# Inputs laid out as SBUF holds them, norm weights beside the key weights, and another order for the first key products

### What does this kernel compute?

```python
x = x + tanh(g_xattn) * attention(ctx, layernorm(x))
#   kv = [LN1(ctx); LN2(latents)] @ Wkv      487 x 256 @ 256 x 2048
#   q  = LN2(latents) @ Wq                   112 x 256 @ 256 x 1024
#   16 heads of 64, softmax, then @ Wo       112 x 1024 @ 1024 x 256
x = x + tanh(g_ffn) * ffn(layernorm(x))
#   gate = softmax(xf @ gate_w.T), the best 2 of 4 experts, weights normalised
#   expert(t) = (silu(t @ g.T) * (t @ u.T)) @ d.T    hidden width 688
#   plus one shared expert of the same shape
```

### What does the change do?

It does four things. Every input but the context lies in memory as SBUF holds it, so that each partition's part of a transfer is one run. The key and the value weights come in two transfers of 512 columns each, and the first of them also carries the norm weights and gates, 64 columns. An expert comes in two transfers, not four, and Wo in two, not one. And the first four key tiles take the rounded weights first, then the weights' rests, then the values' rests; the dummy products after the first turn are 3, not 4.

```diff
-WARM = (17, 4)
+WARM = (17, 3)
+LINE = 64
...
-        small = sb(life, "small", [P, 4 * C + 2])
...
+        HALF_W = C * HALF
+        KV_AT = [[0, HALF_W + LINE], [2 * HALF_W + LINE, 3 * HALF_W + LINE]]
+        small = raw0[:, HALF_W:HALF_W + LINE]
...
-            def load_kv(k, part, done):
-                width = INNER // len(done)
-                cols = slice(part * width, (part + 1) * width)
-                sp.dma_start(wkv_raw[:, k, :, cols],
-                             Wkv[:, k * INNER:(k + 1) * INNER][:, cols]
-                             .rearrange("(c p) n -> p c n", p=P)).then_inc(done[part], 16)
+            def load_kv(k, half, done):
+                first = KV_AT[k][half]
+                end = first + HALF_W + (LINE if (k, half) == (0, 0) else 0)
+                sp.dma_start(raw0[:, first:end], Wkv[:, first:end]).then_inc(done[half], 16)
 
             load_ctx(0, 0, SR - ODD)
-            sp.dma_start(x1[:, :, :], x.rearrange("b l d -> l b d")).then_inc(x_in, 16)
+            sp.dma_start(x1[:, :, :], x).then_inc(x_in, 16)
             load_kv(0, 0, wk_in)
             load_kv(0, 1, wk_in)
             load_ctx(1, 0, SR - ODD)
             load_ctx(1, SR - ODD, SR)
-            load_kv(0, 2, wk_in)
-            load_kv(0, 3, wk_in)
-            sp.dma_start(wq[:, :, :], Wq.rearrange("(c p) n -> p c n", p=P)).then_inc(wq_in, 16)
+            sp.dma_start(wq[:, :, :], Wq).then_inc(wq_in, 16)
             load_kv(1, 0, wv_in)
             load_kv(1, 1, wv_in)
...
             def load_expert(e):
                 raw = raws[e]
...
+                for cols in slice(0, GUW), slice(GUW, FW):
+                    sp.dma_start(raw[:, cols], experts[e, :, cols]).then_inc(expert_in[e], 16)
...
             def keys_with_hi(b, j):
...
-                    pe.wait_ge(wk_lo, j // 2 + 1)
+                    pe.wait_ge(wk_hi, j // 2 + 1)
...
                 for c in range(C):
-                    for w in wkv_h, wkv_l:
-                        pe.matmul(k_bank(b, j)[:, 0:KW], w[:, 0, c, j * P:(j + 1) * P],
-                                  kv_h[:, c, b, :], start=(c == 0 and w is wkv_h), stop=False)
+                    pe.matmul(k_bank(b, j)[:, 0:KW], wkv_h[:, 0, c, j * P:(j + 1) * P],
+                              kv_h[:, c, b, :], start=(c == 0), stop=False)
+
+            def keys_with_rests(b, j):
+                if b == 0 and j % 2 == 0:
+                    pe.wait_ge(wk_lo, j // 2 + 1)
+                for c in range(C):
+                    pe.matmul(k_bank(b, j)[:, 0:KW], wkv_l[:, 0, c, j * P:(j + 1) * P],
+                              kv_h[:, c, b, :], start=False, stop=False)
...
-            for j in range(3):
+            for j in range(HP):
                 keys_with_hi(0, j)
-            for j in range(3):
+            for j in range(HP):
+                keys_with_rests(0, j)
+            for j in range(HP):
                 keys_with_lo(0, j)
-            for j in range(3, PAIRS):
+            for j in range(HP, PAIRS):
                 project_k(0, j)
...
-            act.dma_start(small[:, :], small_in_all).then_inc(small_in, 16)
             act.wait_ge(const_set, 6)
             act.activation(unread[:, :], neghalf[:, 0:1], ACT.Exp)
-            act.wait_ge(small_in, 16)
+            act.wait_ge(wk_in[0], 16)
             act.activation(tgate[:, :], gates, ACT.Tanh).then_inc(tanh_done, 1)
-            kv_weights_hi(0, 0)
-            kv_weights_hi(0, 1)
+            kv_weights_hi(0, 0, 4)
+            kv_weights_hi(0, 1, 4)
...
                 if b == 0:
-                    dve.wait_ge(small_in, 16)
+                    dve.wait_ge(wk_in[0], 16)
```

More of the change, by code:

```diff
@@ L33, with flamingo_block @@
 TOKENS = 4
-WARM = (17, 4)
-def flamingo_block(nc, x, ctx_in, Wq, Wkv, Wo, small_in_all, gate_wT, gate_upT, downT, out):
-    B, L, D = x.shape
+WARM = (17, 3)
+LINE = 64
+def flamingo_block(nc, x, ctx_in, Wq, Wkv, Wo, gate_w, experts, out):
+    L, B, D = x.shape
     S = ctx_in.shape[1]
-    INNER = Wq.shape[1]
-    E1, IP, _ = downT.shape
-    E = E1 - 1
+    INNER = Wq.shape[2]
+    E = gate_w.shape[2]
+    E1 = E + 1
     C = D // P
@@ L53, in flamingo_block @@
     assert B == 2 and H == 2 * PAIRS and S % CT == 0 and KW - SK == 1 and C == 2 and INNER == 1024
-    MT = IP // P
-    REST = gate_upT.shape[2] - 2 * MT * P - 64
+    MT = 5
     M6 = MT + 1
-    assert MT == 5 and IP - MT * P == 64 and 0 < REST <= 64
+    REST = experts.shape[2] // C - M6 * D // C - 2 * MT * P - 64
+    assert 0 < REST <= 64
     ROWS = [slice(0, P)] * MT + [slice(64, 64 + REST)]
@@ L66, in flamingo_block @@
     FW = GUW + M6 * D
-    FULL = GUW + MT * D
+    assert experts.shape == (E1, P, FW)
     FIRST_SPLIT = 2
@@ L180, in flamingo_block, with wkv_raw, wo_raw @@
         wkv_l = wkv_lo[:, :].rearrange("p (k c n) -> p k c n", k=2, c=C)
-        wkv_raw = raw0[:, 0:2 * C * INNER].rearrange("p (k c n) -> p k c n", k=2, c=C)
-        wo_raw = raw0[:, 0:PAIRS * D].rearrange("p (j d) -> p j d", j=PAIRS)
+        HALF_W = C * HALF
+        KV_AT = [[0, HALF_W + LINE], [2 * HALF_W + LINE, 3 * HALF_W + LINE]]
+        assert 4 * HALF_W + LINE <= FW and HP * D == HALF_W
+        def wkv_raw(k, half):
+            return raw0[:, KV_AT[k][half]:KV_AT[k][half] + HALF_W].rearrange(
+                "p (c n) -> p c n", c=C)
+        def wo_raw(half):
+            return raw0[:, KV_AT[0][half]:KV_AT[0][half] + HALF_W].rearrange(
+                "p (j d) -> p j d", j=HP)
+        small = raw0[:, HALF_W:HALF_W + LINE]
         lnw = small[:, 0:4 * C].rearrange("p (w c) -> p w c", c=C)
@@ L191, in flamingo_block @@
         yb = [bank[2:4], bank[6:8]]
-        x_in, small_in, wq_in, wo_in, gw_in, out_done = map(sem, (
-            "x_in", "small_in", "wq_in", "wo_in", "gw_in", "out_done"))
+        x_in, wq_in, gw_in, out_done = map(sem, ("x_in", "wq_in", "gw_in", "out_done"))
+        wo_in = [sem(f"wo_in{i}") for i in range(2)]
         ctx_loaded = [sem(f"ctx_loaded{b}") for b in range(B)]
-        wk_in = [sem(f"wk_in{i}") for i in range(4)]
+        wk_in = [sem(f"wk_in{i}") for i in range(2)]
         wv_in = [sem(f"wv_in{i}") for i in range(2)]
@@ L329, in _ @@
             load_ctx(1, SR - ODD, SR)
-            load_kv(0, 2, wk_in)
-            load_kv(0, 3, wk_in)
-            sp.dma_start(wq[:, :, :], Wq.rearrange("(c p) n -> p c n", p=P)).then_inc(wq_in, 16)
+            sp.dma_start(wq[:, :, :], Wq).then_inc(wq_in, 16)
             load_kv(1, 0, wv_in)
             load_kv(1, 1, wv_in)
[L336 to L339, removed]
+            sp.wait_ge(wk_lo, 4)
+            for half in range(2):
+                sp.dma_start(wo_raw(half), Wo[:, half * HP:(half + 1) * HP, :]
+                             ).then_inc(wo_in[half], 16)
+            sp.dma_start(gw[:, :, :], gate_w).then_inc(gw_in, 16)
             def load_expert(e):
                 raw = raws[e]
[L343 to L351, removed]
+                for cols in slice(0, GUW), slice(GUW, FW):
+                    sp.dma_start(raw[:, cols], experts[e, :, cols]).then_inc(expert_in[e], 16)
             sp.wait_ge(kvt_done, C * B)
@@ L435, in project_k @@
                 keys_with_hi(b, j)
+                keys_with_rests(b, j)
                 keys_with_lo(b, j)
@@ L669, in hidden @@
                 elif m == 0:
-                    pe.wait_ge(expert_in[e], 64)
+                    pe.wait_ge(expert_in[e], 32)
                 if n == TOKENS:
@@ L719, in _ @@
             routing(0)
-            pe.wait_ge(expert_in[0], 64)
+            pe.wait_ge(expert_in[0], 32)
             token_products(0)
@@ L746, in weights_in, with kv_weights_hi @@
                 act.activation(dst, src, ACT.Copy).then_inc(done, 1)
[L748 to L752, removed]
+            def kv_weights_hi(k, part, parts):
+                width = INNER // parts
+                half, at = divmod(part * width, HALF)
+                weights_in(wkv_h[:, k, :, part * width:(part + 1) * width],
+                           wkv_raw(k, half)[:, :, at:at + width], [wk_in, wv_in][k][half],
                            [wk_hi, wv_hi][k])
@@ L823, in _ @@
                           .rearrange("(p r) d -> p r d", r=CT)).then_inc(ctx_loaded[0], 16)
-            act.dma_start(small[:, :], small_in_all).then_inc(small_in, 16)
             act.wait_ge(const_set, 6)
             act.activation(unread[:, :], neghalf[:, 0:1], ACT.Exp)
-            act.wait_ge(small_in, 16)
+            act.wait_ge(wk_in[0], 16)
             act.activation(tgate[:, :], gates, ACT.Tanh).then_inc(tanh_done, 1)
-            kv_weights_hi(0, 0)
-            kv_weights_hi(0, 1)
+            kv_weights_hi(0, 0, 4)
+            kv_weights_hi(0, 1, 4)
             values_in(kv_h, 0).then_inc(kv_hi_act, 1)
             values_in(val, 0).then_inc(val_act, 1)
-            kv_weights_hi(0, 2)
-            kv_weights_hi(0, 3)
+            kv_weights_hi(0, 2, 4)
+            kv_weights_hi(0, 3, 4)
             for j in range(PAIRS):
@@ L837, in _ @@
```

(66 more changed lines are left out.)

### What did one profiled run look like?

One profiled execution on the slowest core, in us unless ns is written; L12 is line 12 of the kernel. 1 busy time (PEld: TensorE's weight loads), 2 busy tenths in 40 slices (PEclk: granted clock), 3 DMA queues, 4 the chain that ended last, 5 costly groups with the idle time before them and its releaser, 6 DMA issues.

```text
span 180.2 us, 3371 instructions; the slowest of 8 cores (178.7 to 180.2 us)
## 1 busy us (share of the span) xinstructions
PE 171.8 (95%) x1272; PEld 143.3 (80%) x1272; DVE 102.9 (57%) x248; ACT 96.3 (53%) x212; POOL 51.3 (28%) x65
## 2 busy tenths in 40 slices
PE   6769999999999999999999899899999999999993
PEld 6658878967767877778777699358999999999992
DVE  0878833533855574453865663412695588876452
ACT  3165678355966656463665755125544666653340
POOL 1379556802894320232243440102100000000000
PEclk9999999999999999999999999999999999999999
DMA  5898530077006800000000000599983000000001
GB/s 131 181 271 324 148 105 0 0 220 271 5 0 179 307 10 4 0 0 4 0 0 0 4 2 0 194 256 276 344 287 125 0 0 0 4 0 0 4 0 51
DMA packets 9601, 16.70 MB, mean 93 GB/s; under 512 B 952, under 2 KB 7288, under 8 KB 9586
## 3 DMA queue, kind: packets, MB, share of 16 engines
q1 hardware_dynamic: 9432, 16.47, 30.1%
q10 hardware_dynamic: 154, 0.02, 0.1%
HBM read 16.26 MB, written 0.23 MB: 91 GB/s over the span
## 4 chain that ended last, share of the span: by engine, by line
PE 90%; DMA 5%; ACT 1%; issue 1%; DVE 1%; SPq 1%; DVEq 0%
PE bank L375 13%; PE bank L377 13%; PE bank L376 13%; PE bank L421 8%; PE bank L504 8%; PE bank L547 8%; PE bank L521 7%; PE bank L690 6%; PE bank L715 6%; DMA raw<-in_wkv 5%; PE bank L645 4%; PE bank L430 4%; PE bank L390 0%; PE bank L657 0%; DVE nmax L1027 0%
## 5 line engine op out<-in xcount | busy, mean ns | idle before, releaser
L1313 POOL TENSOR_SCALAR prob<-prob,rinv 112x487 f32<-112x487 f32 x32 | 21.6, 688 | 44.5 <-DVE rinv L1034 44.5
L1027 DVE TENSOR_REDUCE nmax<-bank 112x1 f32<-112x487 f32 x32 | 19.8, 660 | 20.9 <-PE bank L504 20.8
L801 ACT ACTIVATE prob<-bank,nmax 112x487 f32<-112x487 f32 x32 | 21.0, 663 | 14.4 <-DVE nmax L1027 14.4
L916 ACT ACTIVATE sl<-bank 128x224 f32<-128x224 f32 (+1 forms) x26 | 9.2, 356 | 24.2 <-PE bank L377 16.2
L1217 DVE TENSOR_TENSOR h<-bank,sl 128x224 f32<-128x224 f32 (+1 forms) x26 | 10.2, 391 | 15.5 <-ACT sl L916 12.8
L375 PE MATMUL bank<-xnT_h,w_h 128*128 128x224 f32 (+1 forms) x66 | 18.5, 280 | 0.0
L376 PE MATMUL bank<-xnT_h,w_l 128*128 128x224 f32 (+1 forms) x66 | 18.1, 274 | 0.0
L377 PE MATMUL bank<-xnT_l,w_h 128*128 128x224 f32 (+1 forms) x66 | 18.0, 273 | 0.0
L547 PEld LDWEIGHTS bank<-probT,v 122*64 122x64 f32 x256 | 12.4, 136 | 5.0 <-issue 4.3
L1223 DVE TENSOR_TENSOR w_l<-raw,w_h 128x720 fp32r<-128x720 f32 x18 | 16.2, 902 | 0.0
L547 PE MATMUL bank<-probT,v 122*64 122x112 f32 x256 | 15.6, 265 | 0.0
(11 more groups left out here) (133 smaller groups left out, 403.8 us busy)
## 6 DMA issues: line engine op xcount, KB each, us to landing
raw<-in_gate_upT SPq DMA_DIRECT2D x5, 1392.0 KB, 8.8
raw<-in_downT SPq DMA_DIRECT2D x5, 640.0 KB, 9.7
raw<-in_wkv SPq DMA_DIRECT2D x4, 256.0 KB, 9.0
wq<-in_wq SPq DMA_DIRECT2D x1, 1024.0 KB, 10.2
raw<-in_wkv SPq DMA_DIRECT2D x2, 512.0 KB, 10.8
raw<-in_wo SPq DMA_DIRECT2D x1, 1024.0 KB, 8.0
ctx_raw<-in_ctx SPq DMA_DIRECT2D x2, 360.0 KB
raw<-in_downT SPq DMA_DIRECT2D x10, 64.0 KB, 10.8
```

The source lines that it names most:

```text
L801: act.activation(prob[:, n % 4, 0:SK], score_banks(b, j)[u][0:L, 0:SK], ACT.Exp, bias=nmax[:, n:n + 1], accum_out=rsum[:, n:n + 1]).then_i ...
L1027: dve.tensor_reduce(nmax[:, n:n + 1], score_banks(b, j)[u][0:L, 0:SK], AX.X, ALU.max, negate=True).then_inc(maxed, 1)
L1313: pool.tensor_scalar(prob[:, n % 4, 0:SK], prob[:, n % 4, 0:SK], rinv[:, n:n + 1], 1.0, ALU.mult, ALU.mult).then_inc(normed, 1)
```

### How fast was the old version?

| what | value |
|---|---|
| time, median of 3 runs (lowest to highest) | 183.58 us (183.55 to 184.01) |
| the profiled execution's own time; its span | 182.37 us; 180.2 us |
| TensorE matmuls busy | 171.8 us (95%) |
| VectorE, ScalarE, GpSimd busy | 102.9, 96.3, 51.3 us |
| chain that ended last, by engine | PE 90%, DMA 5% |
| TensorE's longest waits | 1.8 us before L421, 1.5 us before L576, 1.2 us before L390, 0.5 us before L645, 0.5 us before L504 |
| DMA in the span | 9,601 packets, 16.70 MB; under 2 KB 7,288 |
| norm weights (small), issue to landing | issued at 1.30 us, 4.8 us |
| granted TensorE clock of this core | 1.000 |

### Did it help?

The edit cost 1.4% of the run time.

The kernel became slower: 184.86 us (median of 4 executions, 184.57 to 186.49) against 183.56 us (4 executions, 182.35 to 184.01) in the same comparison, a ratio of 1.0144 with a 95% interval of [1.0086, 1.0201]. I had forecast 182.6 us. In some executions the cores of a die run at a lower granted clock and take some 20 us longer; these are left out of all medians, ratios and counts.

The account below looks back on a forecast made before the run. TensorE was taken to bound the kernel, busy 171.8 of 180.2 us; an earlier first key product was to save 1.0 us, 183.6 - 1.0 = 182.6 us, range 181.6 to 183.7.

Parts of the forecast that it names:

- The new order (...) gives GpSimd more room, so no new wait follows: First four key tiles: rounded weights, rests, then value rests were to give GpSimd more room, adding no new wait.
- the second batch's rows come forward with GpSimd: Second batch's rows, done at 18.42 us, were to follow GpSimd forward by about the same, with perhaps 0.1 lost.
- the transfer lands at about 8.6 us and the first key product starts at 11.1, a gain of 1.0: Kernel start: merged 544 KB transfer lands at 8.6 us, not 10.5; first key product at 11.1, not 12.14 us.
- slow case: Long rows no faster at the start: landing near 10.9 us, first product at 13.4, kernel 184.9 us; slower given 0.09.
- the sum: Whole kernel: 183.6 us less the 1.0 us gained at the first key product, giving 182.6 us.
- ScalarE's work behind the landing: Before the first key product: tanh 0.2, two roundings 1.26, values 0.98, some 0.1 between, 2.5 us in all.
- TensorE is saturated later: After the first key product TensorE runs almost without a gap, 34.98 of 35 us, so an earlier start reaches the end.
- The faster expert transfers: Expert weights load faster, but no wait of TensorE is for them, so that gives nothing.

### Why was the prediction wrong?

**The outcome and its cause.** The change made the kernel slower by 1.4% (184.86 against 183.56 us) by two faults which between them hit every core, so that no core was left to gain. First, on five of eight cores GpSimd's subtraction for the value weights (1,024 columns, 2.3 to 2.5 us) began while VectorE was still at the second of the second batch's three context rows, and the third row took 2.43 to 2.55 us instead of 0.4; TensorE stood still for 1.9 to 2.0 us, and on two of the five, the slowest core among them, its granted clock then fell from 1.00 to 0.50 (2.4 and 1.2 GHz) for 3.4 us. Second, on the three other cores the single 544 KB transfer landed at 9.6 to 10.0 us, ScalarE's 2.2 us came behind it, TensorE waited 1.9 to 2.6 us, and its clock fell likewise. With the subtraction held until the rows were written and 11 dummy products more before the first key product, the kernel took 183.28 us, 0.9955 of the kernel before, which took 184.0 us on that chip; with the first alone it took 1.0061, with the second alone 1.013.

**"The new order (...) gives GpSimd more room, so no new wait follows": wrong, and the step that failed.** The prediction had the second batch's rows come forward with GpSimd, and kept their 2.03 us. But the rows began 0.4 to 1.6 us later on six cores and 0.3 to 0.4 earlier on two, and the subtraction 0.3 to 1.7 us earlier on each of the five that were hit. The second batch's context now queues behind 1 MB of keys and not behind half of that: it landed at 12.2 to 13.9 us (10.1 to 12.7 before), and on six of the eight cores VectorE's work on it began right behind that landing. On core 7 VectorE was still busy then; there the rows began at 15.99 us (15.41 before), 0.6 us later as everything on VectorE since the first context rows, which landed at 5.39 and not 4.83 us. GpSimd's subtraction for the value weights began earlier, on core 7 at 17.41 us (18.05 before), as those weights landed at 16.19 and not 16.89 us. So it started 0.2 us before VectorE's last row. Before the change the rows were through in time on every core, on one of them narrowly: on core 6 the subtraction started at 17.86 us, 0.04 us after the second row had ended, and the last row ended at 18.14 as usual. The Trainium skill, "SBUF — State Buffer", section "SBUF: two separate sides", says that GpSimd's instructions and VectorE's in a two-port mode, or with two inputs in SBUF, take a shared port pair as an exclusive lock, held by whoever starts first for the whole instruction. The trace agrees in its times, though it does not show the mode of the row's instruction: on every core hit the row ended 0.15 us after the end of GpSimd's. The old profile had shown it: one of the three rows took 1.39 us beside a 1.29 us GpSimd instruction, and I read the 2.03 us as their plain length.

**That the transfer lands at about 8.6 us and the first key product starts at 11.1, a gain of 1.0: met on four cores, wrong for the kernel.** On cores 2, 4, 6 and 7 it landed at 7.3 to 8.9 us and the product started at 10.16 to 11.11; on the four others it landed at 9.6 to 10.0 and the product started at 11.85 to 12.23. And the 12.14 us from which I counted the gain was the latest of eight; the others had started at 10.38 to 11.06. The median core started at 10.93 us before and at 11.48 after: for it the change cost 0.55 us, as all of ScalarE's work waited for one landing. The two landing times do not follow from the prediction's own terms either: 1,000 KB from 4 us on land at some 8.4 us at 230 GB/s, not 8.6, and at 9.6 to 9.7 us at 180 GB/s, not at the 10.9 of its slow case.

**The clock: absent from the sum.** No core's clock fell in the profile before, with waits up to 1.8 us. After the change it fell on all three cores with waits of 1.9 to 2.6 us, and again on two cores that stood still for the rows. These three took 13.1 us from the first key product to the values, where every core had taken 11.5 to 11.8 before: 1.3 to 1.6 us lost, more than the forecast gain. With only GpSimd's subtraction held until the rows were written, a core that had waited 3.2 us and then ran 6.8 us at half clock needed 14.3 us, where a core at full clock needed 11.9. The Trainium skill, "TensorE: Matmul & The Clock Gate", Part 1, says that the throttled clock passes 4 of 8 pulses, 1.2 GHz in place of 2.4; the trace agrees: 0.50 is the lowest granted clock of any 1 us stretch.

**The slow case that the prediction named** (long rows no faster, first product at 13.4 us, 184.9 us) met the time by luck and not for its reason: the queues did run faster, 246 against 180 GB/s from 4 to 8 us, and no first product was later than 12.23 us.

**What held.** ScalarE's work behind the landing, put at 2.5 us: 2.25 us from the landing to the first key product on the six cores where the landing set the start; on cores 4 and 7 the product waited for the turned rows and the dummies instead. TensorE is saturated later, so what is lost at the start is lost at the end: the values' first product moved from 23.86 to 26.17 us on the slowest cores' chains, 2.3 us, and the span grew by 2.4 (180.2 to 182.6). The faster expert transfers gave nothing, 34.98 us busy of 35 in the middle as before. The new order of the products is not what makes the two faults: with the old order put back both were there, and the kernel took 1.0094 of before.

Left open: whether the landings spread because eight cores read the same weights at once. No run changed that.

### What carries over to other kernels?

When data will land earlier, list who it wakes and where that work falls: an engine off the critical path that starts 1 us sooner can hold back one on it. Read the start of a kernel on every core and not on the profiled one alone, since the slowest core sets the time and the landing that counts is the latest. Merging transfers moves fewer packets, but makes the first use wait for the last byte of the whole and puts all the work behind one landing; where a wait near 2 us in front of TensorE can come of it, fill it. Then look again at what the later start meets: filling alone moved the collision to other cores here, and the kernel took 1.013 of before.

### What did the runs show of the hardware?

A 0.4 us VectorE row that met a GpSimd subtraction already running took until 0.15 us past its end: 1.38 us beside one of 1.28, and 2.43 us beside one of 2.48. A few hundredths of a microsecond decide 2 us: where the subtraction began 0.02 or 0.03 us before the preceding row had ended (cores 2 and 0 after the change), the last row took 2.5 us; where it began 0.04 us behind that end (core 6 before), the row took 0.40. The wait stands in the profile as busy time of the row, not as idle time, so no list of waits charges it to GpSimd's subtraction.

Idle stretches of TensorE of 1.8 us or less left the clock at 1.00 in the profile before and waits of 0.7 to 1.3 us did so after; waits of 1.9 to 2.6 us before the first key product halved it on all three cores, for 3.4 us each. With only GpSimd's subtraction held, waits of 2.3 to 3.2 us did so on all four cores that had one, for 6.8 us after the 3.2; one of 2.6 us with the old order of the products did so for 6.8 us too. Waits of 2.0 us for the rows did so on two of five cores, with 11 more dummy products on all four, and waits of 1.6 to 1.7 us, with the old order of the products, on none of four. Near 2 us the length of the wait does not settle it: with the keys in four transfers one core that had waited 1.9 us fell and one that had waited 2.0 us did not, and with the old order one that had waited 2.2 us did not.

The kernel before runs near the same edge: in 8 of 15 of its executions beside the experiments one to three cores had a mean clock of 0.991, and those took 183.8 to 184.5 us; four of the others took 181.6 to 181.9, and the other three took 183.4 to 183.6, with one core 1.2 to 1.7 us longer than the next and its mean clock at 0.998 or more. Which of the two faults it was in these executions is not shown, as no trace of them was kept. Filling the wait in the changed kernel with 11 more dummy products, and holding GpSimd's subtraction until the rows are written (seven executions within 183.05 to 183.56 us), gives up the best case and removes the spread.
